# The sum of squares of an FFN product: four plain fp32 products per batch, or eight one-pass products of a high and a low half

## The chip, the core and the metric

One core of a Trainium2 chip runs one transformer block. The metric is the device time of one execution in microseconds, median over runs. TensorE (PE) multiplies 128x128 stationary tiles with moving tiles and writes PSUM; its weight loads (PEld) are instructions of their own in the trace. VectorE (DVE), ScalarE (ACT) and GpSimd (POOL) do the elementwise work, SyncE (SP) issues the DMAs. Each engine works through its own list in order, and the engines wait for each other by semaphores.

## The reference, cut to what matters

Here x is 2 batches of 512 tokens of 256 values; the hidden size is 1024. The attention half stands ahead of this and is not touched.

```
gu = einsum('bsd,hd->bsh', x, ternary_quant(w_gate_up))
gate, up = split(gu, 2, axis=-1)
h = silu(gate) * up
inv = rsqrt(mean(h * h, axis=-1) + eps)
out = einsum('bsh,dh->bsd', h * inv, ternary_quant(w_proj))
```

The factor inv belongs to a token, so the kernel multiplies the output product by it at the end instead of multiplying h ahead of it.

## The kernel before

Attention comes first; the FFN's first square is written at 62.0 us. The FFN is computed transposed: a unit u (0 to 15) is a tile of 128 hidden values by the 512 tokens of one batch b. `HIDDEN` gives units 0 to 7 to batch 0 and 8 to 15 to batch 1, so `LAST_OF` is 7 and 15.

What is done for one unit:

- PE, `hidden("gate", u)` and `hidden("up", u)`: four matmuls each (two halves of the 256 inputs, times the high half `hhi` and the low half `hlo` of the input), 512 columns, in the one-pass format fp32r (L1385).
- ACT, `silu(u)` (L605), from the gate's PSUM bank to `sg`.
- DVE, `product(u)` (L976): up times silu, in place in the up's bank.
- ACT, `square(u)` (L617) to `sq`, and `product_hi(u)` (L623): the product rounded to fp32r, `ghi`.
- DVE, `product_lo(u)` (L982): product minus `ghi`, rounded to fp32r, `glo`. This is the last reader of the up's bank: semaphore `s_glo`.
- POOL, `accumulate(u)` (L448): `acc` of the batch plus `sq`.

When a batch's `acc` is complete, 128 partial sums per token are left, one per partition. `squares(b)` (L1394) sums over the partitions: for each of the four groups of 128 tokens a matmul with `acc` as the stationary tile and one column of ones as the moving one. Both are fp32 tiles in the plain format, for which the trace has two matmul records and two weight loads per matmul. `mean_squares(b)` on DVE (L987) reads the four columns, `rms_of(b)` on POOL (L438) takes the power -0.5, and `scaled(n)` on DVE (L997) multiplies an output tile by it. `output(n)` on PE (L1405) is the output product of 128 tokens: 16 matmuls of 256 columns, with `ghi` and `glo` as the stationary tiles; it asks for `s_glo` of the batch's last unit and for all transposed weights (`s_wT`, last written by ACT's `w_t(5, 0)` and `w_t(5, 1)`, L598). Then come DVE's `output(n)` (L1002), the residual, and a store of two tiles at a time by SP.

The eight PSUM banks are handed out by the table `_ORDER`: an entry ends with its bank, and `take` makes PE wait until the last reader of the bank's use before has finished. For a gate that reader is `silu`, for an up `product_lo`, for an output tile `scaled`, for the sum of squares `mean_squares`. All orders on the engines are written out by hand. In this kernel, `squares(0)` stands on PE between `hidden("gate", 13)` and `hidden("up", 13)`, and `squares(1)` between `output(3)` and `output(4)`.

Of the kernel before, what the change touches and what calls it, by code (L numbers as in the profile page):

```python
# [25 lines left out]
F32 = mybir.dt.float32  # L26
F32R = mybir.dt.float32r
BF16 = mybir.dt.bfloat16
I16 = mybir.dt.int16
ALU = mybir.AluOpType  # L30
ACT = mybir.ActivationFunctionType
AX = mybir.AxisListType

P = 128
B, S, D = 2, 512, 256
HID = 4 * D
TB = S // P
# [14 lines left out]
RMS_EPS = 2.0 ** -23  # L52
# [12 lines left out]
LAST_OF = [max(u for u, h in enumerate(HIDDEN) if h[1] == b) for b in range(B)]  # L65
# [13 lines left out]
    ("gate", 7, 3), ("up", 7, 0), ("gate", 8, 2), ("up", 8, 3), ("gate", 9, 4), ("up", 9, 1), ("gate", 10, 6),  # L79
# [3 lines left out]
]  # L83
USES, BEFORE, _last = {}, {}, {}
for _u in _ORDER:
# [7 lines left out]
def build(nc, x_d, wqkv_d, bqkv_d, wout_d, bout_d, wgu_d, wpr_d, c_d, wmod_d, out_d):  # L93
    ctx = ExitStack()
    with ctx:
        attention, loading = ExitStack(), ExitStack()

        def sb(name, shape, dt=F32, scope=ctx):
            return scope.enter_context(nc.sbuf_tensor(name, shape, dt))

        def sem(name):
            return ctx.enter_context(nc.semaphore(name))
# [5 lines left out]
        ones = sb("ones", [P, P])  # L108
# [37 lines left out]
        msq = sb("msq", [P, NT])  # L146
# [18 lines left out]
        sg = sb("sg", [P, 2, S])  # L165
        sq = sb("sq", [P, NSQ, S])
        acc = sb("acc", [P, B, S])
        y = sb("y", [P, 2, D])

        wqkv = sb("wqkv", [P, 3, 2, D + 2], scope=attention)  # L170
# [31 lines left out]
        s_const = sem("s_const")  # L202
# [64 lines left out]
        s_glo = sem("s_glo")  # L267
        s_sq = sem("s_sq")
        s_acc = sem("s_acc")
        s_msq = sem("s_msq")  # L270
        s_rms = sem("s_rms")
        s_out = sem("s_out")

        def written(eng, *use):

            k, n = USES[use]
            eng.wait_ge(bank_written[k], n + 1)
            return bank[k]
# [19 lines left out]
        def added(u):  # L298

            return sum(1 for c, b, t in HIDDEN[:u + 1] if c * CT + t)  # L300
# [195 lines left out]
        def _(act):  # L496
            def load_c():
                act.dma_start(crow[:, :], c_d).then_inc(d_c, 16)
# [5 lines left out]
            def load_modulation(part):  # L504
                act.dma_start(wmod[:, :, 0:2 * D], wmod_d.rearrange("(p k) n -> p k n", p=P)[:, :, 0:2 * D])\
                   .then_inc(d_modA, 16)
# [82 lines left out]
            def w_t(k, half):  # L589
                c = QORDER[k]  # L590
                act.wait_ge(d_wT[k], 16)
                if c < GU_CHUNKS:
                    src = wTb[:, k % 2, half:CH // P:2, :]
                    ins = act.activation(wguT[:, c, half, :, :], src, ACT.Copy)
                else:
                    oc = c - GU_CHUNKS
                    src = wTb[:, k % 2, half * CT:(half + 1) * CT, :]
                    ins = act.activation(wprT[:, half * CT:(half + 1) * CT, oc * P:(oc + 1) * P], src, ACT.Copy)  # L598
                ins.then_inc(s_wT, 1)

            def silu(u):
                ps = written(act, "gate", u)
                if u >= 2:
                    act.wait_ge(s_g, u - 1)
                act.activation(sg[:, u % 2, :], ps[:, :], ACT.Silu).then_inc(s_sg, 1)  # L605

            def square(u):
                c, b, t = HIDDEN[u]
                ps = bank[USES[("up", u)][0]]
                if c * CT + t == 0:  # L610
                    dst = acc[:, b, :]
                else:
                    dst = sq[:, u % NSQ, :]
                    if u >= NSQ and added(u - NSQ):
                        act.wait_ge(s_acc, added(u - NSQ))
                act.wait_ge(s_g, u + 1)
                act.activation(dst, ps[:, :], ACT.Square).then_inc(s_sq, 1)  # L617

            def product_hi(u):
                c, b, t = HIDDEN[u]  # L620
                ps = bank[USES[("up", u)][0]]
                act.wait_ge(s_g, u + 1)
                act.activation(ghi[b][:, c * CT + t, :], ps[:, :], ACT.Copy).then_inc(s_ghi, 1)  # L623

            load_c()
            load_modulation(0)
            load_rows()
# [99 lines left out]
            square(11)  # L727
            silu(13)
            product_hi(11)
            silu(14)  # L730
            w_t(5, 0)
            w_t(5, 1)
# [6 lines left out]
            product_hi(14)  # L739
            square(15)  # L740
            product_hi(15)


        @block.vector
        def _(dve):
# [227 lines left out]
            def product(u):  # L973
                ps = written(dve, "up", u)
                dve.wait_ge(s_sg, u + 1)
                dve.tensor_tensor(ps[:, :], ps[:, :], sg[:, u % 2, :], ALU.mult).then_inc(s_g, 1)  # L976

            def product_lo(u):
                c, b, t = HIDDEN[u]
                ps = bank[USES[("up", u)][0]]  # L980
                dve.wait_ge(s_ghi, u + 1)
                dve.tensor_tensor(glo[b][:, c * CT + t, :], ps[:, :],  # L982
                                  ghi[b][:, c * CT + t, :].bitcast(F32), ALU.subtract).then_inc(s_glo, 1)

            def mean_squares(b):
                ps = written(dve, "ms", b)
                dve.tensor_scalar(msq[:, b * TB:b * TB + TB], ps[:, 0:TB], 1.0 / HID, RMS_EPS,  # L987
                                  ALU.mult, ALU.add).then_inc(s_msq, 1)

            def scaled(n):  # L990
                b = n // TB
                ps = written(dve, "Y", n)
                if n % TB == 0:
                    dve.wait_ge(s_rms, b + 1)
                if n == 0:
                    dve.wait_ge(d_gb, 16)
                dve.scalar_tensor_tensor(y[:, n % 2, :], ps[:, 0:D], rms[:, n:n + 1], gbB[:, b, :],  # L997
                                         ALU.mult, ALU.mult).then_inc(s_y, 1)

            def output(n):  # L1000
                dve.wait_ge(s_y, n + 1)
                dve.tensor_tensor(x[:, n, :], x[:, n, :], y[:, n % 2, :], ALU.add).then_inc(s_out, 1)  # L1002
# [161 lines left out]
            quantise(5, 6)  # L1164
            product(11)
            product(12)
            mean_squares(0)
            product(13)
            product_lo(10)
            product(14)  # L1170
            product_lo(11)
            product_lo(12)
            product_lo(13)
            product_lo(14)
            product(15)
            product_lo(15)
            scaled(0)
            output(0)
            scaled(1)
            output(1)  # L1180
            scaled(2)
            output(2)
            mean_squares(1)
            scaled(3)
            output(3)
            scaled(4)
            output(4)
            scaled(5)
# [8 lines left out]
        def _(pe):  # L1197
            def take(*use):

                k, n = USES[use]  # L1200
                if n:
                    pe.wait_ge(*reader_done(*BEFORE[use]))
                return bank[k]

            def done(ins, *use):
                ins.then_inc(bank_written[USES[use][0]], 1)
# [182 lines left out]
            def squares(b):  # L1389

                ps = take("ms", b)
                pe.wait_ge(s_acc, added(LAST_OF[b]))
                for i in range(TB):
                    ins = pe.matmul(ps[:, i:i + 1], acc[:, b, i * P:(i + 1) * P], ones[:, 0:1],  # L1394
                                    start=True, stop=True)
                done(ins, "ms", b)

            def output(n):
                b, i = n // TB, n % TB
                pe.wait_ge(s_wT, 2 * NCH)  # L1400
                pe.wait_ge(s_glo, LAST_OF[b] + 1)
                ps = take("Y", n)
                for ht in range(HT):
                    for h, half in enumerate((ghi, glo)):
                        ins = pe.matmul(ps[:, 0:D], half[b][:, ht, i * P:(i + 1) * P], wprT[:, ht, :],  # L1405
                                        start=(ht == 0 and h == 0), stop=(ht == HT - 1 and h == 1))
                done(ins, "Y", n)
# [97 lines left out]
            hidden("gate", 12)  # L1505
            hidden("up", 12)
            hidden("gate", 13)
            squares(0)
            hidden("up", 13)
            hidden("gate", 14)  # L1510
            hidden("up", 14)
            hidden("gate", 15)
            hidden("up", 15)
            output(0)
            output(1)
            output(2)
            output(3)
            squares(1)
            output(4)
            output(5)  # L1520
            output(6)
            output(7)
# [24 lines left out]
```

## Time and profile before

| what | value |
|---|---|
| median of 3 runs | 114.41 us (114.3 to 114.57) |
| the profiled execution, its own time | 113.4 us |
| its span, first to last instruction | 111.6 us |
| PE busy | 106.8 us, 96% |
| DVE, ACT, POOL busy | 92.4, 75.5, 49.4 us |

The times of the rows are us from the start of the span. The profiled execution took 113.4 us by the clock that gives the median, 1.8 us more than its span; a difference in span is carried over to the median. A matmul's record is longer than the distance to the next, since matmuls are pipelined: costs on PE are read from one start to the next.

### The profile page before, as it was taken

To read this page: it belongs to the slowest core of one execution; us is meant where nothing else is said; L and a number is where in the kernel's file an instruction comes from. 1 tells how busy PE (TensorE), PEld (TensorE's weight loads), DVE (VectorE), ACT (ScalarE), POOL (GpSimd) and SP (SyncE) were. 2 spreads that over 40 slices of the span, in tenths; PEclk is the share of its full clock that TensorE was granted. 3 is DMA by queue.
4 is the path that set the end of the run, shared out by engine and by line. 5 is a ranking of instruction groups with operands and counts; after the bars stand their busy time and mean duration, and the time that the engine had idled before them with its cause. 6 is when DMAs were issued, how large, how long until landed. Compare 5 with 4: busy or idle time off the path is not lost.

```text
span 111.6 us, 2059 instructions
## 1 busy us (share of the span) xinstructions
PE 106.8 (96%) x636; PEld 92.7 (83%) x636; DVE 92.4 (83%) x243; ACT 75.5 (68%) x184; POOL 49.4 (44%) x64
## 2 busy tenths in 40 slices
PE   5999999999999999999999999999999999999970
PEld 5988987998886888888888888887888889999970
DVE  0376999999989999989999999999989766558551
ACT  0504759989999687769897899679999697300000
POOL 4070078008079000650098777525964829633000
PEclk9999999999999999999999999999999999999999
DMA  3899999600504000500040140002500500002222
GB/s 106 289 344 374 356 354 395 234 3 0 78 25 84 10 0 0 94 0 6 15 82 0 24 70 3 0 0 103 94 0 0 94 0 0 6 0 94 94 94 94
DMA packets 13158, 10.10 MB, mean 90 GB/s; under 512 B 7766, under 2 KB 11100, under 8 KB 13148
## 3 DMA queue, kind: packets, MB, share of 16 engines
q1 hardware_dynamic: 12864, 9.44, 29.0%
q10 hardware_dynamic: 284, 0.53, 1.4%
q8 instruction: 5, 0.08, 0.3%
q14 instruction: 5, 0.04, 0.3%
HBM read 7.35 MB, written 1.05 MB: 75 GB/s over the span
## 4 chain that ended last, share of the span: by engine, by line
PE 90%; DMA 5%; DVE 1%; ACTq 0%; issue 0%
PE bank L1385 27%; PE bank L1337 15%; PE bank L1405 14%; PE bank L1372 12%; DMA wmod<-in_L_wmod 5%; PE bank L1295 5%; PE bank L1236 3%; PE bank L1363 3%; PE bank L1248 2%; PE bank L1313 2%; PE bank L1265 2%; PE bank L1394 1%; PE bank L1324 1%; PE bank L1303 1%; PE bank L1275 1%; PE bank L1284 1%
## 5 line engine op out<-in xcount | busy, mean ns | idle before, releaser
L1385 PE MATMUL bank<-hhi,wguT 128*128 128x512 f32 x64 | 25.9, 404 | 0.0
L1385 PE MATMUL bank<-hlo,wguT 128*128 128x512 f32 x64 | 25.3, 395 | 0.0
L448 POOL TENSOR_TENSOR acc<-acc,sq 128x512 f32<-128x512 f32 x14 | 19.6, 1399 | 12.1 <-ACT sq L617 11.7
L442 POOL TENSOR_TENSOR hlo<-h,hhi 128x512 fp32r<-128x512 f32 x6 | 7.8, 1301 | 17.8 <-ACT hhi L530 11.5
L1405 PE MATMUL bank<-wprT,ghi 128*128 128x256 f32 x64 | 15.5, 284 | 0.0
L1405 PE MATMUL bank<-wprT,glo 128*128 128x256 f32 x64 | 15.4, 283 | 0.0
L1372 PE MATMUL bank<-V,PT 128*128 128x256 f32 x64 | 14.8, 379 | 0.0
L1385 PEld LDWEIGHTS bank<-hhi,wguT 128*128 128x128 f32 x64 | 12.0, 188 | 2.8 <-issue 0.2
L1385 PEld LDWEIGHTS bank<-hlo,wguT 128*128 128x128 f32 x64 | 12.0, 188 | 2.7
L982 DVE TENSOR_TENSOR glo<-bank,ghi 128x512 fp32r<-128x512 f32 x16 | 10.8, 683 | 3.2 <-ACT ghi L623 3.2
L1372 PEld LDWEIGHTS bank<-V,PT 128*128 128x128 f32 x64 | 11.8, 190 | 1.5
L1405 PEld LDWEIGHTS bank<-wprT,glo 128*128 128x128 f32 x64 | 12.3, 192 | 0.0
L1405 PEld LDWEIGHTS bank<-wprT,ghi 128*128 128x128 f32 x64 | 12.3, 192 | 0.0
L976 DVE TENSOR_TENSOR bank<-bank,sg 128x512 f32<-128x512 f32 x16 | 10.8, 690 | 1.2 <-PE bank L1385 1.2
L605 ACT ACTIVATE sg<-bank 128x512 f32<-128x512 f32 x16 | 9.8, 612 | 2.8 <-PE bank L1385 1.4
L623 ACT ACTIVATE ghi<-bank 128x512 fp32r<-128x512 f32 x16 | 9.9, 618 | 0.0
L617 ACT ACTIVATE sq<-bank 128x512 f32<-128x512 f32 x14 | 8.5, 610 | 1.9 <-DVE bank L976 1.9
L427 POOL TENSOR_TENSOR x<-x,gcbB_sb 128x256 f32<-128x256 f32 x8 | 7.3, 927 | 3.3 <-DMA gcbB_sb<-gcb_scratch 3.3
L578 ACT ACTIVATE absw<-wq 128x64 bf16<-128x64 bf16 x32 | 7.7, 248 | 0.0
L431 POOL TENSOR_SCALAR ve<-mv 128x1 f32<-128x1 f32 x8 | 2.6, 327 | 11.2 <-DVE mv L922 11.1
L997 DVE SCALAR_TENSOR_TENSOR y<-bank,rms,gbB_sb 128x256 f32<-128x256 f32 x8 | 3.9, 481 | 4.3 <-PE bank L1405 2.6
L958 DVE SCALAR_TENSOR_TENSOR quant<-wq,ginv 128x1024 int16<-128x1024 bf16 x6 | 7.3, 1219 | 0.0
(131 smaller groups left out, 248.9 us busy)
## 6 DMA issues: line engine op xcount, KB each, us to landing
raw<-in_L_ffn_w_gate_up SPq DMA_DIRECT2D x4, 512.0 KB, 8.9
x<-in_L_attn_hidden_states SPq DMA_DIRECT2D x4, 256.0 KB, 4.8
raw<-in_L_ffn_w_proj SPq DMA_DIRECT2D x2, 512.0 KB, 5.6
out<-x SPq DMA_DIRECT2D x4, 256.0 KB, 2.0
wqkv<-in_L_attn_w_qkv SPq DMA_DIRECT2D x3, 256.0 KB, 6.2
wmod<-in_L_wmod SPq DMA_DIRECT2D x1, 768.0 KB, 10.7
wmod<-in_L_wmod ACTq DMA_DIRECT2D x1, 512.0 KB, 6.0
wout<-in_L_attn_w_out SPq DMA_DIRECT2D x1, 256.0 KB, 5.9
```

What stands on the lines that cost most here:

```text
L442: pool.tensor_tensor(hlo[:, dc, use % B, :], h32[:, dc, :], hhi[:, dc, use % B, :].bitcast(F32), ALU.subtract).then_inc(s_lo[use], 1)
L448: pool.tensor_tensor(acc[:, b, :], acc[:, b, :], sq[:, u % NSQ, :], ALU.add).then_inc(s_acc, 1)
L578: ins = act.activation(absw[:, cols_g], wq[:, c, cols_g], ACT.Abs, accum_out=gsum[:, c, g:g + 1])
L605: act.activation(sg[:, u % 2, :], ps[:, :], ACT.Silu).then_inc(s_sg, 1)
L617: act.activation(dst, ps[:, :], ACT.Square).then_inc(s_sq, 1)
L623: act.activation(ghi[b][:, c * CT + t, :], ps[:, :], ACT.Copy).then_inc(s_ghi, 1)
L976: dve.tensor_tensor(ps[:, :], ps[:, :], sg[:, u % 2, :], ALU.mult).then_inc(s_g, 1)
L982: dve.tensor_tensor(glo[b][:, c * CT + t, :], ps[:, :], ghi[b][:, c * CT + t, :].bitcast(F32), ALU.subtract).then_inc(s_glo, 1)
L1337: ins = pe.matmul(out, a[h], b[g], start=(k == h == g == 0), stop=(h == 1 and k == steps - 1))
L1372: ins = pe.matmul(ps[:, 0:D], PT[:, n % 2, k * P:(k + 1) * P], V[:, b * TB + k, :], start=(k == 0), stop=(k == TB - 1))
L1385: ins = pe.matmul(ps[:, :], wguT[:, c + (0 if name == "gate" else PR_CHUNKS), dc, t, :], half[:, dc, b, :], start=(dc == 0 and h == 0), st ...
L1405: ins = pe.matmul(ps[:, 0:D], half[b][:, ht, i * P:(i + 1) * P], wprT[:, ht, :], start=(ht == 0 and h == 0), stop=(ht == HT - 1 and h == 1))
```

## The change

`ACT.acc_hi(b)` rounds `acc` to fp32r (`acch`), and for batch 0 also makes the fp32r tile `onesr` of two columns. `DVE.acc_lo(b)` takes the rest (`accl`). `squares(b)` multiplies both halves, each with two columns of ones, so it has eight one-pass matmuls where it had four plain ones; `mean_squares` reads every second column. In the order of PE `squares(0)` goes behind `output(0)` and `squares(1)` behind `output(4)`; `mean_squares(0)` goes behind `product_lo(15)`, `mean_squares(1)` behind DVE's `output(3)`.

```diff
-    ("up", 10, 4), ("gate", 11, 2), ("up", 11, 6), ("gate", 12, 0), ("up", 12, 5), ("gate", 13, 7), ("ms", 0, 1),
-    ("up", 13, 2), ("gate", 14, 3), ("up", 14, 7), ("gate", 15, 4), ("up", 15, 1), ("Y", 0, 3), ("Y", 1, 6),
-    ("Y", 2, 0), ("Y", 3, 5), ("ms", 1, 7), ("Y", 4, 3), ("Y", 5, 2), ("Y", 6, 6), ("Y", 7, 5),
+    ("up", 10, 4), ("gate", 11, 2), ("up", 11, 6), ("gate", 12, 0), ("up", 12, 5), ("gate", 13, 7), ("up", 13, 2),
+    ("gate", 14, 3), ("up", 14, 7), ("gate", 15, 4), ("up", 15, 1), ("Y", 0, 3), ("ms", 0, 2), ("Y", 1, 6),
+    ("Y", 2, 0), ("Y", 3, 5), ("Y", 4, 3), ("ms", 1, 7), ("Y", 5, 2), ("Y", 6, 6), ("Y", 7, 5),
...
+            def acc_hi(b):
+                if b == 0:
+                    act.wait_ge(s_const, 2)
+                    act.activation(onesr[:, :], ones[:, 0:2], ACT.Copy)
+                act.wait_ge(s_acc, added(LAST_OF[b]))
+                act.activation(acch[:, b, :], acc[:, b, :], ACT.Copy).then_inc(s_acch, 1)
...
             product_hi(11)
+            acc_hi(0)
             silu(14)
...
             product_hi(15)
+            acc_hi(1)
...
+            def acc_lo(b):
+                dve.wait_ge(s_acch, b + 1)
+                dve.tensor_tensor(accl[:, b, :], acc[:, b, :], acch[:, b, :].bitcast(F32),
+                                  ALU.subtract).then_inc(s_accl, 1)
...
-                dve.tensor_scalar(msq[:, b * TB:b * TB + TB], ps[:, 0:TB], 1.0 / HID, RMS_EPS,
+                dve.tensor_scalar(msq[:, b * TB:b * TB + TB], ps[:, 0:2 * TB:2], 1.0 / HID, RMS_EPS,
...
-                pe.wait_ge(s_acc, added(LAST_OF[b]))
+                pe.wait_ge(s_accl, b + 1)
                 for i in range(TB):
-                    ins = pe.matmul(ps[:, i:i + 1], acc[:, b, i * P:(i + 1) * P], ones[:, 0:1],
-                                    start=True, stop=True)
+                    for h, half in enumerate((acch, accl)):
+                        ins = pe.matmul(ps[:, 2 * i:2 * i + 2], half[:, b, i * P:(i + 1) * P], onesr[:, :],
+                                        start=(h == 0), stop=(h == 1))
```

On PE, the first place. Of the kernel before, the rows from `squares(0)` to the first row of `gate 15`, one row per instruction, with the bank and the semaphores it may wait for:

```order
L1394 MATMUL bank1<-ones,acc 128x1 [waits s_acc,s_glo]
L1394 MATMUL bank1<-ones,acc 128x1 x3
L1385 MATMUL bank2<-hhi,wguT 128x512 [waits s_sg]
...
L1385 MATMUL bank3<-hhi,wguT 128x512 [waits s_glo]
...
L1385 MATMUL bank7<-hhi,wguT 128x512 [waits s_sg]
...
L1385 MATMUL bank4<-hhi,wguT 128x512 [waits s_glo]
```

These are `squares(0)`, then the first matmuls of up 13, gate 14, up 14 (bank 7, read by `silu(13)`) and gate 15 (bank 4, read last by `product_lo(10)`). In the changed kernel the four units follow gate 13 without anything between, with the same banks and the same semaphores, and `squares(0)` stands behind `output(0)`:

```order
L1427 MATMUL bank3<-wprT,glo0 128x256
L1416 MATMUL bank2<-onesr,acch 128x2 [waits s_accl,s_glo]
L1416 MATMUL bank2<-onesr,accl 128x2
...
L1427 MATMUL bank6<-wprT,ghi0 128x256 [waits s_glo,s_wT]
```

The eight matmuls stand between the last of `output(0)` and the first of `output(1)`. Their bank 2 was used by up 13 before, so the `s_glo` of the row is that of `product_lo(13)`; in the kernel before bank 1 was used by up 9.

On DVE, the changed kernel from `product(13)` to `product(15)` (`accl` is the new one):

```order
L990 TENSOR_TENSOR bank2<-bank2,sg 128x512 [waits s_sg,bank_written2]
L996 TENSOR_TENSOR glo1<-bank4,ghi1 128x512 [waits s_ghi]
L990 TENSOR_TENSOR bank7<-bank7,sg 128x512 [waits s_sg,bank_written7]
L996 TENSOR_TENSOR glo1<-bank6,ghi1 128x512 [waits s_ghi]
L1001 TENSOR_TENSOR accl<-acc,acch 128x512 [waits s_acch]
L996 TENSOR_TENSOR glo1<-bank5,ghi1 128x512 [waits s_ghi]
L996 TENSOR_TENSOR glo1<-bank2,ghi1 128x512 [waits s_ghi]
L996 TENSOR_TENSOR glo1<-bank7,ghi1 128x512 [waits s_ghi]
L990 TENSOR_TENSOR bank1<-bank1,sg 128x512 [waits s_sg,bank_written1]
```

Before, the same rows stood here without `accl`, and `mean_squares(0)` stood ahead of the first. The fourth of the `glo1` rows, from bank 2, is `product_lo(13)`.

On ACT, the changed kernel from `silu(13)`, whose bank is 7, on:

```order
L610 ACTIVATE sg<-bank7 128x512 [waits s_g,bank_written7]
L628 ACTIVATE ghi1<-bank6 128x512 [waits s_g]
L633 ACTIVATE onesr<-ones 128x2 [waits s_const]
L635 ACTIVATE acch<-acc 128x512 [waits s_acc]
L610 ACTIVATE sg<-bank3 128x512 [waits s_g,bank_written3]
L603 ACTIVATE wprT<-wTb 128x4x128 [waits d_wT5] x2
```

Two instructions are new between `product_hi(11)` and `silu(14)`.

## Rows read from the trace of the kernel before

**Rows 1.** The page: busy time of engines, and granted TensorE clock in 40 slices.

```profile
PE 106.8 (96%) x636; PEld 92.7 (83%) x636; DVE 92.4 (83%) x243; ACT 75.5 (68%) x184; POOL 49.4 (44%) x64
...
PEclk9999999999999999999999999999999999999999
```

**Rows 2.** Waits of PE, the longest: line, waited for, us, times, longest.

```profile
PE bank L1211 <- POOL nhalf L402: 1.2, 1, 1.2
```

**Rows 3.** Chain that ended last, three pieces: start, us, what.

```profile
91.96 7.67 PE bank L1405 x64
...
100.42 7.79 PE bank L1405 x64
...
108.23 0.50 DVE y L997
```

**Rows 4.** Timeline of the weight loads (PEld) around both squares: start, us, what.

```profile
86.02 1.09 PEld L1394 LDWEIGHTS bank<-ones,acc 128*128 128x128 f32 x8
87.03 0.19 PEld L1385 LDWEIGHTS bank<-hhi,wguT 128*128 128x128 f32 x1
87.14 0.19 PEld L1385 LDWEIGHTS bank<-hlo,wguT 128*128 128x128 f32 x1
...
99.35 0.98 PEld L1394 LDWEIGHTS bank<-ones,acc 128*128 128x128 f32 x8
100.25 0.19 PEld L1405 LDWEIGHTS bank<-wprT,ghi 128*128 128x128 f32 x1
```

**Rows 5.** Timeline of PE: behind squares(1), the start of gate 15, the start of output(0).

```profile
99.47 0.95 PE L1394 MATMUL bank<-ones,acc 128*128 128x1 f32 x8
100.28 0.36 PE L1405 MATMUL bank<-wprT,ghi 128*128 128x256 f32 x1
100.48 0.28 PE L1405 MATMUL bank<-wprT,glo 128*128 128x256 f32 x1
...
89.93 0.40 PE L1385 MATMUL bank<-hhi,wguT 128*128 128x512 f32 x1
...
91.80 0.28 PE L1405 MATMUL bank<-wprT,ghi 128*128 128x256 f32 x1
91.92 0.28 PE L1405 MATMUL bank<-wprT,glo 128*128 128x256 f32 x1
```

**Rows 6.** Timeline of DVE: product(13), product_lo(10), product_lo(13), scaled(0).

```profile
88.27 0.70 DVE L976 TENSOR_TENSOR bank<-bank,sg 128x512 f32<-128x512 f32 x1 [0.64 <-PE bank L1385]
88.87 0.68 DVE L982 TENSOR_TENSOR glo<-bank,ghi 128x512 fp32r<-128x512 f32 x1
...
92.82 0.69 DVE L982 TENSOR_TENSOR glo<-bank,ghi 128x512 fp32r<-128x512 f32 x1 [0.28 <-ACT ghi L623]
...
98.90 0.48 DVE L997 SCALAR_TENSOR_TENSOR y<-bank,rms,gbB_sb 128x256 f32<-128x256 f32 x1 [1.42 <-POOL rms L438]
```

**Rows 7.** Timeline of ACT: silu(13), product_hi(11), silu(14), w_t(5, 0), product_hi(13).

```profile
87.56 0.59 ACT L605 ACTIVATE sg<-bank 128x512 f32<-128x512 f32 x1
88.03 0.61 ACT L623 ACTIVATE ghi<-bank 128x512 fp32r<-128x512 f32 x1
89.20 0.60 ACT L605 ACTIVATE sg<-bank 128x512 f32<-128x512 f32 x1 [0.56 <-PE bank L1385]
89.69 0.62 ACT L598 ACTIVATE wprT<-wTb 128x512 fp32r<-128x512 bf16 x1
...
92.17 0.62 ACT L623 ACTIVATE ghi<-bank 128x512 fp32r<-128x512 f32 x1
```

**Rows 8.** ACT by line and shape: its smallest copy, and its fp32r copy from SBUF.

```profile
L530 ACT ACTIVATE hhi<-h 128x512 fp32r<-128x512 f32 x4 | 2.5, 623 | 0.0
L510 ACT ACTIVATE ec<-ccols_sb 128x4 f32<-128x4 f32 x1 | 0.2, 205 | 0.5 <-DVE ccols_sb L774 0.5
```

**Rows 9.** Timeline of POOL: accumulate(15), rms_of(0).

```profile
96.41 1.30 POOL L448 TENSOR_TENSOR acc<-acc,sq 128x512 f32<-128x512 f32 x1 [0.90 <-ACT sq L617]
97.78 1.03 POOL L438 TENSOR_TENSOR rms<-msq,nhalf 128x4 f32<-128x4 f32 x1
```

More of the change, by code:

```diff
@@ L167, in build @@
         acc = sb("acc", [P, B, S])
+        acch = sb("acch", [P, B, S], F32R)
+        accl = sb("accl", [P, B, S], F32R)
+        onesr = sb("onesr", [P, 2], F32R)
         y = sb("y", [P, 2, D])
@@ L269, in build @@
         s_acc = sem("s_acc")
+        s_acch = sem("s_acch")
+        s_accl = sem("s_accl")
         s_msq = sem("s_msq")
@@ L1166, in _ @@
             product(12)
-            mean_squares(0)
             product(13)
@@ L1171, in _ @@
             product_lo(11)
+            acc_lo(0)
             product_lo(12)
@@ L1176, in _ @@
             product_lo(15)
+            mean_squares(0)
             scaled(0)
@@ L1180, in _ @@
             output(1)
+            acc_lo(1)
             scaled(2)
             output(2)
-            mean_squares(1)
             scaled(3)
             output(3)
+            mean_squares(1)
             scaled(4)
@@ L1507, in _ @@
             hidden("gate", 13)
-            squares(0)
             hidden("up", 13)
@@ L1514, in _ @@
             output(0)
+            squares(0)
             output(1)
@@ L1517, in _ @@
             output(3)
+            output(4)
             squares(1)
-            output(4)
             output(5)
```

## The prediction

> **What bounds the kernel now.** I read the page first. PE is busy for 96% of the span, and the granted clock is at its full level, 2.4 GHz, in all 40 slices [rows 1], so no term below depends on the clock. Then the waits of PE: the longest is 1.2 us at the first warm-up line, at the very start, and none of the FFN's lines has one [rows 2]. Last the chain that ended last: in the part that the change touches it runs through PE alone, four output tiles in 7.67 us and again four in 7.79 us up to 108.2 us, and only then through DVE's last tile [rows 3]. So whatever is added to PE's list, or makes PE wait, moves the end by its full size, and whatever is taken off PE moves it only if no semaphore holds PE in its place. One output tile takes 7.67 / 4 = 1.92 us, 16 matmuls at 0.12 us.
>
> The reader should see that PE not waiting is not the same as PE having nothing close behind it. The change takes work out of one place on PE and puts it in another, so each semaphore between the two places must be compared with PE's new time.
>
> **The price of the sum of squares on PE.** Four plain matmuls stand in the trace as eight weight loads and eight matmuls. The eight loads begin at 99.35 us and the next tile's load at 100.25: 0.90 us, 0.112 us for each. At squares(0) it is 86.02 to 87.03, where the first gap is the 512-column matmul ahead [rows 4]. The moving tile has one column, so it can't be streaming that takes 0.112 us: it is the load of a 128x128 stationary tile. Is a load for a one-pass product shorter? The two loads right behind squares(0), at 87.03 and 87.14, are fp32r tiles of the hidden products, and they too are 0.11 us apart [rows 4]. In the changed kernel there are eight one-pass matmuls, each with a stationary tile of its own, hence again eight loads. I therefore take 8 x 0.112 = 0.90 us per batch, the same as before. The number of passes falls, the number of loads doesn't. The second column of ones costs nothing beside that.
>
> The bounds for a load of the new kind, called p: above 0.12 us, the spacing of the 256-column one-pass products [rows 5], which have their load hidden under the one ahead. Below, nothing but the columns: a 512-column and a 256-column product could give a price per column, but no row has a narrow one-pass product, so I go to zero plus a hundredth. I take 0.112, the nearest row.
>
> By a rule of the Trainium skill the price can be worked out too: the page "TensorE: Matmul & The Clock Gate", section "LDWEIGHTS (loading the stationary operand)", has a load cost its columns over 1.2 in ns, whatever the rows; for 128 columns that is an estimate of 107 ns, and the trace's 112 agrees.
>
> **Where squares(0) is taken away.** Before, squares(0) pushed up 13, gate 14, up 14 and gate 15 back by 0.9 us. Without it gate 15, which began at 89.93 us [rows 5], would begin at about 89.04. Two semaphores stand in between. Up 14 takes the bank of gate 13, which silu(13) frees at 87.56 + 0.59 = 88.15 us [rows 7]; up 14 would want to start its load at 87.9, and loses 0.2 to 0.3. Gate 15 takes the bank of up 10, freed by product_lo(10). On DVE that stands behind product(13), which itself needs silu(13): it can start at 88.18 instead of 88.27. So product_lo(10) ends at 88.87 - 0.09 + 0.68 = 89.46 instead of 89.55 [rows 6]. PE loads 0.07 us later and gate 15 starts at about 89.6 to 89.7. Of the 0.9 us that were taken away 0.3 are left, the rest is a new wait. Output(0) then begins at about 91.5 us instead of 91.80 [rows 5].
>
> **ACT ahead of silu(14).** ACT was idle for 0.56 us there, waiting for PE [rows 7]. Now it makes `onesr` and `acch`. The smallest copy takes 0.205 us and the SBUF copy to fp32r 0.623 [rows 8], but ACT starts the next one sooner than a record ends: product_hi(11) starts 0.47 us behind silu(13). I take 0.1 and 0.48. So silu(14) starts at 88.03 + 0.48 + 0.1 + 0.48 = 89.09 to 89.3 against 89.20 before: no change within 0.1. The cover is that idle time, and it is used up. With the full records, 0.83 us, silu(14) and all of ACT behind it would come 0.14 to 0.26 later. On DVE `acc_lo(0)` (0.69 us like the other subtractions [rows 6]) stands in front of product_lo(12), where DVE waited for ACT; product(14) also comes earlier, as PE no longer holds it. No cost.
>
> **Where squares(0) is put.** Its bank 2 was up 13's, so it must wait for product_lo(13). That starts at 92.82, waits there for product_hi(13) of ACT [rows 6], which is at 92.17 [rows 7] at the end of a packed stretch of ACT that begins with silu(14) and w_t(5, 0), and so isn't moved by PE. It ends at 93.51. PE, with output(0) from 91.5, is ready to load for squares(0) at 91.5 + 1.92 - 0.12 = 93.3, waits 0.2 and loads at 93.51 + 0.07 = 93.58. Eight loads later, at 94.48, it loads for output(1). In the kernel before, the second matmul behind such eight loads starts 0.23 us behind the next tile's load (100.25 to 100.48 [rows 4, 5]); so output(1)'s second matmul starts at 94.71. Before it started at 91.80 + 1.92 + 0.12 = 93.84 [rows 3, 5]. From here on PE is 0.87 us behind. It is the whole price of squares(0): before its place was paid for by a wait that nobody saw.
>
> **The rest.** squares(1) costs 0.90 us before and after. Behind output(4) it needs `accl` of batch 1: accumulate(15) ends at 97.71 [rows 9], the copy on ACT by 98.4, and DVE's subtraction comes behind two output tiles that start at 98.90 [rows 6], so about 101.3. PE ends output(4) at 94.4 + 4 x 1.92 = 102.1. No wait. The rms of batch 0 starts on POOL at 97.78 because accumulate(15) stands ahead of it [rows 9], and the new mean_squares(0) at about 97.5 is in time, so scaled(0) stays at 98.90 and bank 3 is free for output(4) at 100.2. rms of batch 1 comes at about 104.5, four us ahead of DVE's last tile. No DMA is added, no queue of SP or POOL is passed; stores follow DVE.
>
> **The sum**: no change of PE's own work (0.90 + 0.90 against 0.90 + 0.90), new waits of about 0.65 ahead of gate 15 and 0.2 ahead of squares(0): +0.87 us. As a formula, with p for the load: 93.58 + 8p for the load of output(1) against 93.60, and 8p against 0.90 for squares(1), so 16p - 0.92. The profiled execution of 113.4 us would become 114.27, a ratio of 1.0077; on the median of 114.41 us that is **115.3 us**. A measurement of this kernel can tell about 0.2%, 0.23 us, from no change.
>
> **The rivals.**
>
> A, faster: the narrow one-pass product isn't held by its load. Then the wait for product_lo(13) is paid, but the sixteen matmuls cost next to nothing. At p = 0.01 the formula gives -0.76, 113.65 us. It turns to faster by over 0.2% when p is below 0.043. For it speaks that the trace has no narrow one-pass product; against it the two fp32r loads 0.11 us apart [rows 4]. The section "Back-to-back issue gap" of the Trainium skill's page "TensorE: Matmul & The Clock Gate" has a floor of about 25 ns from start to start for narrow products; by that alone the estimate would be 16 x 0.025 - 0.92 = -0.5 us. I give it 0.05.
>
> B, no difference: a load for one pass takes half of one for the plain format. A plain record covers two passes, so it could cover a load of double length; p = 0.056 gives -0.02, 114.4 us. Against it the same two loads. The same page's section on Fast Weight Load says that loads run about twice as fast when all 128 columns are loaded and the input type isn't FP32; whether fp32r counts as such decides this case, and no run here shows it for a narrow product. I give it 0.08.
>
> C, no difference: PE's new waits don't occur, since silu(13), product_lo(10) and product_lo(13) come earlier than I have them or release PE sooner. Then 0.90 is taken away and 0.90 put back: 114.4 us. For product_lo(13) this needs ACT to run 0.2 us ahead in its packed stretch. 0.05.
>
> D, slower still: the two copies cost ACT their full records, so w_t(5, 0), product_hi(13) and with them squares(0) come up to 0.25 later: +1.1 us, 115.5 us. 0.10.
>
> **How the numbers follow.** The forecast has 0.72, D 0.10, B 0.08, C 0.05, A 0.05. Slower: 0.82. Same: B and C, with a little of the forecast's own lower edge, 0.13. Faster: 0.05. The likeliest case has its own range from 115.05 (waits 0.1 shorter each) to 115.5. To hold eight in ten the range takes in D and goes down to 114.8, for a p of 0.085 or half of the new waits missing; A, B and C stay outside: 0.18. So 114.8 to 115.65.
>
> **What would show it.** In the changed profile PE should have eight matmuls of 128x2 at 0.11 us from start to start; PE should wait for `s_glo` ahead of gate 15 and again ahead of squares(0), that is behind output(0); silu(14) should start within 0.1 us of 89.2 and product_lo(13) within 0.1 of 92.8; output(1) should begin about 0.85 us later than before and nothing should be lost behind it. The forecast is wrong if the spacing of the narrow products is below 0.09 us, or if gate 15 starts before 89.4 and squares(0) before 93.4.

## The result and the profile after

The changed kernel takes 114.86 us (median of 20 runs, 113.83 to 115.4), the kernel before 114.33 us in the same series (20 runs, 112.97 to 114.81). The ratio is 1.0055, 95% interval 1.0034 to 1.0077: slower by 0.6 us. Single runs of one kernel lie up to 1.8 us apart. In the profiled executions much of that is from the start: the first matmul of gate 0 begins at 57.8 us in the profile before and at 59.0 in this one, and this one has a wait of 1.7 us for `wmod` at L1269, on the way there, that was 0.2 us in the other:

```profile
PE bank L1248 <- DMA wmod<-in_L_wmod: 0.2, 1, 0.2
```

The waits of PE in the profile after, with line, releaser, us in total, times and the longest:

```profile
PE bank L1269 <- DMA wmod<-in_L_wmod: 1.7, 1, 1.7
PE bank L1232 <- POOL nhalf L407: 1.2, 1, 1.2
PE bank L1406 <- DVE glo L996: 0.2, 1, 0.2
```

So spans can't be compared directly. From the first matmul of gate 0 to the first of gate 13 every profiled kernel of this study takes 27.47 to 27.48 us, so I count from gate 13's first matmul (85.31 us before, 86.45 after, a shift of 1.14 us) to the start of the last matmul, both read from the timeline of PE: 22.60 us before, 23.21 after, +0.61. That is the 0.55% of the runs. DVE's last output tile starts 0.32 us behind the last matmul in both, so the end moves with PE.

The weight loads after: those of up 14 and of gate 15, which wait, then the eight of squares(0) and the two behind them (columns as in [rows 4]):

```profile
89.34 0.19 PEld L1406 LDWEIGHTS bank<-hhi,wguT 128*128 128x128 f32 x1 [0.37 <-ACT sg L610]
...
90.74 0.19 PEld L1406 LDWEIGHTS bank<-hhi,wguT 128*128 128x128 f32 x1 [0.64 <-DVE glo L996]
...
94.36 0.19 PEld L1427 LDWEIGHTS bank<-wprT,glo 128*128 128x128 f32 x1
94.64 0.19 PEld L1416 LDWEIGHTS bank<-onesr,acch 128*128 128x128 f32 x1
94.75 0.19 PEld L1416 LDWEIGHTS bank<-onesr,accl 128*128 128x128 f32 x1
...
95.42 0.19 PEld L1416 LDWEIGHTS bank<-onesr,accl 128*128 128x128 f32 x1
95.53 0.19 PEld L1427 LDWEIGHTS bank<-wprT,ghi 128*128 128x128 f32 x1
```

The reader should see two things. The loads of the one-pass products are 0.11 us apart, 0.89 us from 94.64 to 95.53 for eight, where the plain ones took 0.90 [rows 4]. And three loads come late: up 14's until silu(13), gate 15's until product_lo(10), squares(0)'s until product_lo(13); the last shows only as 0.28 us from 94.36 to 94.64 where 0.12 is usual. On ACT and DVE, the rows that answer to [rows 6] and [rows 7], first ACT (silu(13), product_hi(11), the two new copies, silu(14)), then DVE (product(13), product_lo(10), and product_lo(13)):

```profile
88.70 0.59 ACT L610 ACTIVATE sg<-bank 128x512 f32<-128x512 f32 x1
89.18 0.61 ACT L628 ACTIVATE ghi<-bank 128x512 fp32r<-128x512 f32 x1
89.65 0.22 ACT L633 ACTIVATE onesr<-ones 128x2 fp32r<-128x2 f32 x1
89.75 0.64 ACT L635 ACTIVATE acch<-acc 128x512 fp32r<-128x512 f32 x1
90.27 0.61 ACT L610 ACTIVATE sg<-bank 128x512 f32<-128x512 f32 x1
```

```profile
89.40 0.70 DVE L990 TENSOR_TENSOR bank<-bank,sg 128x512 f32<-128x512 f32 x1 [0.68 <-ACT sg L610]
90.00 0.68 DVE L996 TENSOR_TENSOR glo<-bank,ghi 128x512 fp32r<-128x512 f32 x1
...
93.90 0.69 DVE L996 TENSOR_TENSOR glo<-bank,ghi 128x512 fp32r<-128x512 f32 x1 [0.28 <-ACT ghi L628]
```

With the shift of 1.14 taken off, silu(14) starts at 89.13 (89.20 before) and product_lo(13) at 92.76 (92.82 before). The copies fit into ACT's idle time, and neither of the two came later. PE came earlier to places that had not come earlier.

### The profile page after: what moved, and what is told of

It reads as the page before. It is cut to its first block, busy times and chain, and to the rows that moved or that the text cites. A ratio compares the mean times of both kernels' runs of the same rounds, so it can differ in the third digit from the quotient of the medians.

```text
span 113.4 us, 2064 instructions
## 1 busy us (share of the span) xinstructions
PE 106.9 (94%) x636; PEld 92.1 (81%) x636; DVE 94.0 (83%) x245; ACT 76.7 (68%) x187; POOL 50.0 (44%) x64
## 4 chain that ended last, share of the span: by engine, by line
PE 77%; DMA 6%; ACT 6%; DVE 3%; POOL 3%; issue 2%; ACTq 1%; DVEq 0%; POOLq 0%
PE bank L1358 15%; PE bank L1406 14%; PE bank L1427 14%; PE bank L1393 12%; DMA wmod<-in_L_wmod 6%; PE bank L1316 5%; PE bank L1257 3%; PE bank L1384 3%; POOL acc L453 3%; PE bank L1269 2%; PE bank L1334 2%; PE bank L1286 2%; ACT sq L622 2%; ACT sg L610 2%; PE bank L1416 2%
```

## The experiments

All are compared by the stretch from gate 13's first matmul to the last matmul, since a difference of this kind is smaller than the spread of the runs; the ratio of the runs to the kernel before, with its interval, stands beside it. "Output spacing" is the distance of the output products' starts.

| kernel | gate 13 to last matmul | output spacing | ratio (95%) |
|---|---|---|---|
| before, two profiles (the second is e9) | 22.60, 22.60 us | 120.0 ns | 0.9991 (0.9946 to 1.0035) |
| changed | 23.21 | 118.3 | 1.0055 (1.0034 to 1.0077) |
| e1, order only | 23.08 | 118.2 | 1.0012 (0.9969 to 1.0054) |
| e2, in the hole | 22.68 | 118.5 | 1.0022 (0.9989 to 1.0054) |
| e3, high half only | 22.31 | 118.3 | 0.9919 (0.9874 to 0.9964) |
| e4, other banks | 22.59 | 118.4 | 1.0011 (0.9974 to 1.0048) |
| e5, bf16 halves | 21.99 | 118.2 | 0.9972 (0.9926 to 1.0018) |
| e6, 128 columns | 23.52 | 119.3 in the first two tiles, then 120.0 | 1.0102 (1.0041 to 1.0163) |
| e7, high half in the hole | 22.00 | 118.5 | 0.996 (0.9907 to 1.0013) |
| e8, before with the tiles | 22.41 | 118.5 | 0.9931 (0.989 to 0.9972) |
| e11, before with 8 bytes | 22.41 | 118.5 | 1.0014 (0.9972 to 1.0056) |
| e10, bf16 and other banks | 21.92 | 118.2 | 0.9936 (0.9886 to 0.9985) |
| e12, e10 and squares(1) later | 21.25 | 118.5 | 0.987 (0.982 to 0.992) |

**e1, the order alone.** The copies and subtractions of `acc` are taken out of the orders of ACT and DVE; the three tiles stay allocated.

```diff
-                pe.wait_ge(s_accl, b + 1)
+                pe.wait_ge(s_acc, added(LAST_OF[b]))
...
-                        ins = pe.matmul(ps[:, 2 * i:2 * i + 2], half[:, b, i * P:(i + 1) * P], onesr[:, :],
+                    ins = pe.matmul(ps[:, i:i + 1], acc[:, b, i * P:(i + 1) * P], ones[:, 0:1],
```

> The new order and the new banks alone: four plain matmuls per batch as before, on acc itself, no high and low half, nothing new on ACT and DVE. My theory (a batch costs eight weight loads on PE in either form, and the loss is PE waiting for silu(13), product_lo(10) and product_lo(13)): as slow as the changed kernel, +0.5 to +0.9 us over before, a wait ahead of gate 15 and one ahead of squares(0). Rival 1 (the one-pass form with its copies on ACT and DVE is what costs, the order is free): equal to before within 0.2%. Rival 2 (one-pass products save some time and the order costs more than that): slower than the changed kernel by over 0.2 us.

The runs leave it open (1.0012, the interval holds both). The trace doesn't: 23.08 us, 0.48 more than before and 0.13 less than the changed kernel. The same two loads wait, and then the plain products take 0.9 us as ever:

```profile
88.57 0.19 PEld L1402 LDWEIGHTS bank<-hhi,wguT 128*128 128x128 f32 x1 [0.36 <-ACT sg L610]
89.97 0.19 PEld L1402 LDWEIGHTS bank<-hhi,wguT 128*128 128x128 f32 x1 [0.63 <-DVE glo L994]
93.75 0.97 PEld L1411 LDWEIGHTS bank<-ones,acc 128*128 128x128 f32 x8
```

The loss belongs to the order and the banks. The form adds 0.13: without the copies on ACT the stretch that begins with w_t(5, 0) starts 0.11 us sooner after gate 13's first matmul (4.19 us against 4.30), product_lo(13) is done 0.13 earlier, and squares(0) waits 0.03 where the changed kernel waits 0.16. So of the two waits I expected here only the one ahead of gate 15 was there in full, and +0.48 is just under my 0.5 to 0.9.

**e2, squares(0) in the hole.** mean_squares(0) also moves, to behind product_lo(10).

```diff
             hidden("gate", 14)
+            squares(0)
             hidden("up", 14)
...
+            acc_hi(0)
             square(11)
...
             product(12)
+            acc_lo(0)
             product(13)
```

> The one-pass form in full, but squares(0) stands on PE between gate 14 and up 14, in the hole where the changed kernel waits for silu(13) and product_lo(10); acc_hi(0) goes into ACT's idle time ahead of square(11), acc_lo(0) into DVE's ahead of product(13). Bank 1 as before. My theory: the 0.9 us of loads lie in what was waiting, PE has no wait of over 0.1 us in the FFN, and the time is that of before within 0.2% (114.3). Rival (the form itself costs): still +0.5 us. Rival (the loads of the one-pass form are shorter): faster than before by over 0.2 us.

22.68 us: 0.53 less than the changed kernel. The runs are level with before (1.0022, its interval holds 1). But I expected no wait over 0.1 us, and there is one of 0.4: `acc_lo(0)` on DVE runs from 88.67 to 89.36 us, squares(0) loads at 89.47 where PE was ready at about 89.08. DVE:

```profile
88.67 0.69 DVE L1001 TENSOR_TENSOR accl<-acc,acch 128x512 fp32r<-128x512 f32 x1
89.45 0.70 DVE L990 TENSOR_TENSOR bank<-bank,sg 128x512 f32<-128x512 f32 x1
```

The hole was filled, and the low half came too late for its front. That is 0.27 us more than a kernel before with the same output spacing (e8, 22.41).

**e3, the high half alone.** `acc_lo` is left out of DVE's order, and squares(b) waits for `acch`.

```diff
-                    for h, half in enumerate((acch, accl)):
-                        ins = pe.matmul(ps[:, 2 * i:2 * i + 2], half[:, b, i * P:(i + 1) * P], onesr[:, :],
-                                        start=(h == 0), stop=(h == 1))
+                    ins = pe.matmul(ps[:, 2 * i:2 * i + 2], acch[:, b, i * P:(i + 1) * P], onesr[:, :],
+                                    start=True, stop=True)
```

> The changed kernel without the low half: the sum of squares is taken from acc rounded to fp32r alone, so the output is less exact. Four one-pass matmuls per batch in place of eight, the order unchanged. My theory (0.112 us per weight load, all of it on the path): 8 loads less, 0.9 us faster than the changed kernel, 0.2 to 0.3 us faster than before; the waits ahead of gate 15 and squares(0) stay. Rival (narrow one-pass products are cheap, p of 0.03): 0.25 us faster than the changed kernel. Rival (a wait elsewhere takes the gain back): under 0.3 us faster.

22.31 us: eight loads fewer save 0.91 us, 0.113 each, against the changed kernel. Each pair of a load and a product costs this, and it is all on the path. Against before it is 0.29 less, as I expected, but 0.19 of that isn't the sum of squares: against e8, which has the same output spacing, it is 0.10. The ratio of the runs, 0.9919, is more than these 0.29 us would make (0.997).

**e4, other banks.**

```diff
-    ("gate", 14, 3), ("up", 14, 7), ("gate", 15, 4), ("up", 15, 1), ("Y", 0, 3), ("ms", 0, 2), ("Y", 1, 6),
+    ("gate", 14, 3), ("up", 14, 1), ("gate", 15, 0), ("up", 15, 7), ("Y", 0, 4), ("Y", 1, 6), ("ms", 0, 2),
...
             output(0)
+            output(1)
             squares(0)
-            output(1)
```

> The changed kernel with other banks: up 14 in the bank of up 9, gate 15 in that of gate 12, up 15 in that of gate 13, output tile 0 in that of up 10, and squares(0) one tile later, behind output(1). Nothing else moves. My theory (the loss is bank waits): PE is held only ahead of output(0), by the last transposed weights, for about 0.2 us; 0.4 to 0.7 us faster than the changed kernel, so 114.3 to 114.5, level with before. Rival (PE loses the time by work, not by waits for banks): no difference from the changed kernel.

22.59 us, 0.62 less than the changed kernel with the same instructions on every engine: the loss was waiting for banks. Up 15 starts 0.65 us sooner after gate 13 (4.67 us against 5.32), and squares(0), one tile later, doesn't wait, which is 0.16 more. That makes 0.81, so 0.19 came back. The wait that I had named is there:

```profile
91.94 0.19 PEld L1427 LDWEIGHTS bank<-wprT,ghi 128*128 128x128 f32 x1 [0.19 <-ACT wprT L603]
```

It costs next to nothing, since the load was early: output(0) starts 0.93 us behind up 15, as in the changed kernel, and its second matmul comes 0.14 instead of 0.12 us later. The rest, 0.17, is a wait that I hadn't expected. PE now reaches squares(1) before `accl` of batch 1 is ready (101.66 + 0.68 = 102.34 us), and its first load stands 0.29 us behind the one ahead, where 0.12 is usual:

```profile
102.16 0.19 PEld L1427 LDWEIGHTS bank<-wprT,glo 128*128 128x128 f32 x1
102.46 0.19 PEld L1416 LDWEIGHTS bank<-onesr,acch 128*128 128x128 f32 x1
```

```profile
101.66 0.68 DVE L1001 TENSOR_TENSOR accl<-acc,acch 128x512 fp32r<-128x512 f32 x1
```

**e5, bf16 halves.**

```diff
-        acch = sb("acch", [P, B, S], F32R)
-        accl = sb("accl", [P, B, S], F32R)
-        onesr = sb("onesr", [P, 2], F32R)
+        acch = sb("acch", [P, B, S], BF16)
+        accl = sb("accl", [P, B, S], BF16)
+        onesr = sb("onesr", [P, 2], BF16)
...
-                dve.tensor_tensor(accl[:, b, :], acc[:, b, :], acch[:, b, :].bitcast(F32),
+                dve.tensor_tensor(accl[:, b, :], acc[:, b, :], acch[:, b, :],
```

> The changed kernel with both halves of acc and the two columns of ones in bf16 instead of fp32r: the same eight one-pass matmuls per batch, the same order and waits, about 16 bits of acc kept. It measures what a weight load costs when the stationary tile is bf16. My theory (a load of 128 columns has one price here, 0.11 us, whatever the type): no difference from the changed kernel within 0.2 us. Rival (a bf16 load takes half as long): spacing of about 0.06 us, 16 x 0.05 = 0.8 us faster than the changed kernel.

My expectation fell, and so did the rival's size. The weight loads of squares(0), the first three and the last two, then output(1)'s:

```profile
94.81 0.10 PEld L1416 LDWEIGHTS bank<-onesr,acch 128*128 128x128 bf16 x1
94.82 0.10 PEld L1416 LDWEIGHTS bank<-onesr,accl 128*128 128x128 bf16 x1
94.85 0.10 PEld L1416 LDWEIGHTS bank<-onesr,acch 128*128 128x128 bf16 x1
...
94.95 0.10 PEld L1416 LDWEIGHTS bank<-onesr,acch 128*128 128x128 bf16 x1
94.98 0.10 PEld L1416 LDWEIGHTS bank<-onesr,accl 128*128 128x128 bf16 x1
95.00 0.19 PEld L1427 LDWEIGHTS bank<-wprT,ghi 128*128 128x128 f32 x1
```

Eight loads take 0.19 us instead of 0.89: 0.025 apart. The stretch falls by 1.22 us, not by two times 0.70. At squares(1) the first bf16 load stands 0.23 us behind the fp32r load ahead of it, where an fp32r one stands 0.12 behind, so this batch gains 0.58 only; e10 and e12 show the same 0.23 at squares(0), and in e12 nothing is waited for there or at squares(1). At squares(0) of this run the wait for product_lo(13) hides it. The last 0.06 is a load of output(4) that waits for scaled(0). Why the first bf16 load comes late wasn't settled. The Trainium skill's page "TensorE: Matmul & The Clock Gate", section "Back-to-back issue gap", has a floor of about 25 ns from start to start; the trace agrees for bf16, 0.025 us. In fp32r the same products stay at 0.111. The run changes the type of the stationary and of the moving tile together and doesn't part them.

**e6, 128 columns.**

```diff
-        onesr = sb("onesr", [P, 2], F32R)
+        onesr = sb("onesr", [P, P], F32R)
...
-                        ins = pe.matmul(ps[:, 2 * i:2 * i + 2], half[:, b, i * P:(i + 1) * P], onesr[:, :],
+                        ins = pe.matmul(ps[:, P * i:P * i + P], half[:, b, i * P:(i + 1) * P], onesr[:, :],
```

> The changed kernel with 128 columns of ones in the moving tile instead of two, so each of the eight matmuls of a batch streams 64 times as many columns. My theory (the spacing is that of the weight loads): spacing still 0.11 us from start to start, the stretch from gate 13 to the last matmul equal to the changed kernel's within 0.1 us. Rival (the spacing is a cost of the matmul itself and grows with its columns): 16 x 126 columns at 0.00044 us, 0.9 us longer.

The spacing is the same with 64 times the columns: eight fp32r loads take 0.89 us here too. Timeline of the weight loads, first and last of squares(0), then the next tile's:

```profile
94.37 0.19 PEld L1416 LDWEIGHTS bank<-onesr,acch 128*128 128x128 f32 x1 [0.17 <-DVE glo L996]
...
95.15 0.19 PEld L1416 LDWEIGHTS bank<-onesr,accl 128*128 128x128 f32 x1
95.26 0.19 PEld L1427 LDWEIGHTS bank<-wprT,ghi 128*128 128x128 f32 x1
```

The stretch is 0.30 us longer than the changed kernel's, more than the 0.1 I allowed, but not in these products: squares(0) starts 0.13 later, behind a copy of `onesr` that takes 0.32 us on ACT instead of 0.22, and the output spacing, 120.0 ns in six of the eight tiles instead of 118.3, gives the other 0.17.

e3 takes away a load and its product together, and e6 rules out the columns. That the price is the load's, and not a fixed one of each product, is seen in the changed kernel's own rows at up 14, whose load comes late (89.34) and so isn't covered by the product ahead:

```profile
89.02 0.40 PE L1406 MATMUL bank<-hlo,wguT 128*128 128x512 f32 x1
89.35 0.50 PE L1406 MATMUL bank<-hhi,wguT 128*128 128x512 f32 x1
89.68 0.39 PE L1406 MATMUL bank<-hlo,wguT 128*128 128x512 f32 x1
```

The hidden products start 0.23 us apart elsewhere. This one has a record 0.10 us longer, and the next starts 0.33 behind it: the same product costs 0.10 more when its load is in the open. No run gave several products to one load, which would show it directly.

**e7, high half in the hole.** The edits of e2 and e3 together, without `acc_lo`.

> The two edits that saved time put together: squares(0) stands in the hole between gate 14 and up 14, and only the high half is multiplied (the low half of acc is left out, so the output is less exact). My theory: eight loads less than before at 0.112 us, no new wait: 0.9 us less than before from gate 13 to the last matmul, 113.4 to 113.6, faster than both kernels. Rival (the hole's wait for silu(13) and product_lo(10) comes back when squares(0) no longer fills it): 0.4 to 0.6 us less only.

22.00 us, 0.60 less than before and 0.41 less than e8: the rival was right. Four loads don't fill the hole, and gate 15 waits for product_lo(10) again:

```profile
90.41 0.19 PEld L1404 LDWEIGHTS bank<-hhi,wguT 128*128 128x128 f32 x1 [0.39 <-DVE glo L996]
```

**e8, e9, e11: where 120.0 and 118.3 ns come from.** e9 is the kernel before once more.

```diff
         acc = sb("acc", [P, B, S])
+        acch = sb("acch", [P, B, S], F32R)
+        accl = sb("accl", [P, B, S], F32R)
+        onesr = sb("onesr", [P, 2], F32R)
```

> The kernel before with the three new tiles allocated and never used, which moves ghi, glo and the attention tiles in memory and nothing else. In the profile of before the output products start every 120.0 ns, in those of the changed kernel and of the four experiments every 118.3. Theory A (the place of the tiles in memory sets it): 118.3 ns here, 0.2 us less from gate 13 to the last matmul than before. Theory B (it varies from execution to execution): 120.0 or 118.3 without regard to the layout, no difference of the medians.

> The kernel before, unchanged, profiled once more. It tells whether the 120.0 ns of its output products belongs to the kernel or to the execution. Theory A (the place of the tiles in memory): 120.0 again. Theory B (the execution): may be 118.3. From gate 13 to the last matmul 22.60 us either way within 0.2. The time of the start (how long PE waits for wmod) is expected to differ from the first profile's 0.2 us.

> The kernel before with only the 8 bytes per partition of the tile of two columns allocated, unused. Theory A1 (the odd 8 bytes shift ghi and glo against 16 or more bytes and that makes the output products 118.3 ns apart): 118.3. Theory A2 (it is the 8 KB of the two large tiles): 120.0. Theory B: either, without regard.

e11 has only the third of these lines. The chain of e9, four tiles and again four, with squares(1) between:

```profile
92.80 7.67 PE bank L1405 x64
100.47 0.79 PE bank L1394 x8
101.26 7.79 PE bank L1405 x64
```

That of e11:

```profile
92.85 7.58 PE bank L1406 x64
100.43 0.79 PE bank L1395 x8
101.21 7.69 PE bank L1406 x64
```

Twice 0.1 us less, from 8 unused bytes per partition that move `ghi` and `glo`; e8 has the same 22.41 us to the hundredth, and e9 the 22.60 of the first profile. It belongs to the layout, by this, not to the execution. The other runs fit: wherever `onesr` takes 8 bytes, or 4 in bf16, the spacing is 118.2 to 118.5 ns, and with its 512 bytes in e6 it is 120.0 again. The runs of e11 can't tell it from nothing (1.0014, 0.9972 to 1.0056), while those of e8 show more than the trace does (0.9931, where 0.19 us would be 0.998), so medians of 12 runs differ by more than their intervals say, and its size rests on the traces. Why these bytes matter wasn't settled.

**e10 and e12, a faster kernel.** e10 has the edits of e4 and e5. e12 also puts squares(1) behind output(5); against e10:

```diff
             output(4)
-            squares(1)
             output(5)
+            squares(1)
             output(6)
```

> The bf16 halves (loads 0.025 us apart in the run before) together with the other banks (no wait ahead of gate 15 and squares(0)). My theory: both gains add, 1.3 to 1.4 us less than the kernel before from gate 13 to the last matmul (21.2 to 21.3 us against 22.6), PE without a wait over 0.1 us except for the transposed weights ahead of output(0); 112.9 to 113.3 us, faster than both kernels. Rival (ACT or DVE becomes the bound of this stretch, so that the next wait takes some of it): under 1 us less.

> The bf16 halves with the other banks, and squares(1) one tile later, behind output(5) in place of output(4), since in the run before PE waited 0.5 to 0.9 us there for accl of batch 1. My theory: that wait vanishes, 21.3 to 21.45 us from gate 13 to the last matmul (22.6 before), the tail behind the last matmul unchanged. Rival (DVE, with scaled(4) to scaled(7) crowded behind a later rms, becomes the end): the matmuls end sooner, but DVE's last tile does not come sooner than in the run before, counted from gate 13.

e10 reached 21.92 us, not 21.3: the rival was right. The wait for `accl` of batch 1, 0.17 us in e4, grew to 0.67 (the first load of squares(1) stands 0.90 us behind the one ahead, 0.23 without a wait). The table of PE's waits gives 0.5 of it:

```profile
PE bank L1232 <- POOL nhalf L407: 1.2, 1, 1.2
PE bank L1269 <- DMA wmod<-in_L_wmod: 0.8, 1, 0.8
PE bank L1416 <- DVE accl L1001: 0.5, 1, 0.5
```

In e12 that wait is gone, as these two loads show (`accl` was done 1.37 us before the second):

```profile
103.04 0.19 PEld L1427 LDWEIGHTS bank<-wprT,glo 128*128 128x128 f32 x1
103.28 0.10 PEld L1416 LDWEIGHTS bank<-onesr,acch 128*128 128x128 bf16 x1
```

The stretch is 21.25 us, 1.35 less than before. It is also 1.35 less than e4: 0.17 of the wait and two times 0.58 for the bf16 batches, which gives 1.33. Its median is 112.95 us (6 runs), ratio 0.987 (0.982 to 0.992), the fastest here. The rival had a point: DVE's last four tiles now stand back to back behind the rms, so the end is DVE's as much as PE's. But the last one starts 21.60 us after gate 13's first matmul, against 22.24 in e10 and 22.92 in the kernel before.

```profile
105.03 0.48 DVE L1016 SCALAR_TENSOR_TENSOR y<-bank,rms,gbB_sb 128x256 f32<-128x256 f32 x1 [1.20 <-POOL rms L443]
105.89 0.48 DVE L1016 SCALAR_TENSOR_TENSOR y<-bank,rms,gbB_sb 128x256 f32<-128x256 f32 x1
...
107.60 0.48 DVE L1016 SCALAR_TENSOR_TENSOR y<-bank,rms,gbB_sb 128x256 f32<-128x256 f32 x1
```

## Why the prediction came out as it did

Slower was forecast, by 0.87 us, 115.3 us; measured were 0.6 and 114.86, only 0.06 above the lower edge of the range. That edge was set for a smaller load price or for missing waits, and neither is what brought the result down to it. Step by step:

- **A load of a one-pass narrow product costs 0.112 us, as a plain one.** Right: 0.111 after (94.64 to 95.53). e6 shows that it isn't the columns, and the rows of up 14 that it is the load. Rivals A and B fall for fp32r. The Trainium skill's page "TensorE: Matmul & The Clock Gate", section "Weight-path perf modes — Fast Weight Load (FWL) and DoubleRow", has loads about twice as fast when all 128 columns are loaded and the input type isn't FP32; the trace has it for bf16, where the loads stand 0.025 us apart against 0.111 and a batch gains 0.58 us of 0.89, and not for fp32r.
- **The wait ahead of gate 15.** Forecast 0.65 us in up 14 and gate 15 together. Up 15 started 5.32 us after gate 13, and with no wait in between 4.67 (e4): 0.65.
- **The wait ahead of squares(0).** Forecast 0.2, measured 0.16 (0.28 for 0.12).
- **ACT and DVE unmoved.** Right within 0.1 us, though product(13) didn't come 0.09 earlier, as I had it, but at 88.26 as before, 0.11 behind the end of silu(13); `onesr` took a slot of 0.10 and `acch` one of 0.52, against 0.1 and 0.48.
- **Nothing behind it.** Right, squares(1) didn't wait. Rivals C and D didn't occur.
- **The term that was missing: the output products.** "From here on PE is 0.87 us behind" took the tiles at 1.92 us each. They took 1.89, since their matmuls were 118.3 instead of 120.0 ns apart. Over eight tiles that gives 0.19 us back, and it isn't the sum of squares at all: e8 and e11 have it without the change. 0.65 + 0.16 - 0.19 = 0.62, against 0.61 measured. The step that failed is the silent one that new tiles cost nothing and give nothing. Without it the change would have cost about 0.8 us, and the forecast would have been closer; that a change in layout took it to the edge of the range and not past it is luck.

## What to carry to other kernels

A matmul with a full stationary tile and a few moving columns costs its weight load: count stationary tiles, not passes, and look at their type, since eight bf16 halves took 0.31 us of PE here, 0.12 of it ahead of the first, and eight fp32r halves 0.89. An engine without a wait is not an engine with slack in front of it: before work is moved out of a place, look up for each semaphore behind it when it is released, because the time may turn into a wait, and give the bank or slot that was freed longest ago. And once a gain is made, look for the next wait before it is counted (e4, e7, e10).

## What the runs showed of the hardware that was not expected

- Eight 128x128 bf16 weight loads with two-column matmuls take 0.19 us, eight in fp32r 0.89 and in plain fp32 0.90. The first bf16 load stands 0.23 us behind an fp32r load, where an fp32r one stands 0.12 behind (e12).
- Eight bytes per partition allocated ahead of `ghi` and `glo` change the spacing of 128x256 fp32r products from 120.0 to 118.5 ns, 0.19 us over 128 of them; with 512 bytes in place of the 8 (e6) it was 120.0 again in six of eight tiles.
